# One GNN kernel: the first attention's scores ahead of the node values' line, and the sort's gathered rows put back six steps later

## The diff under test

In the attention, the scores leave `products` and become a piece of their own, which stands directly behind `turn_rows`; the node values' line and h follow it. Their waits are the same ones as before, each ahead of its own matmuls. In the sort, step b of counting puts block b - 6 (before: b - 3). Behind counting SP first issues the placing steps 0 and 1 without taking rows back, then puts the last six blocks (before: three), then for each of the four slots waits for its puts and takes its block back, and goes on with placing step 2.

```diff
--- before.py
+++ after.py
@@ -415,21 +415,26 @@
             def counting(b, s, turn):
                 beside(load_x, 0, False)(b, s, turn)
                 beside(store_x, 3, False)(b, s, turn)
-                if b >= 3:
-                    put_rows_by(b - 3)
+                if b >= 6:
+                    put_rows_by(b - 6)
 
             def placing(b, s, turn):
                 two_slots(load_keys)(b, s, turn)
-                take_rows_back(b, s, turn)
+                if b >= 4:
+                    take_rows_back(b, s, turn)
                 beside(load_x, 0, True)(b, s, turn)
                 beside(store_x, 3, True)(b, s, turn)
 
             all_blocks(EDGE_BLOCKS, counting, 4)
-            for b in range(EDGE_BLOCKS - 3, EDGE_BLOCKS):
+            for b in range(2):
+                placing(b, b, 0)
+            for b in range(EDGE_BLOCKS - 6, EDGE_BLOCKS):
                 put_rows_by(b)
-            for q in range(4):
-                sp.wait_ge(put_by[q], 16 * len(range(q, EDGE_BLOCKS, 4)))
-            all_blocks(EDGE_BLOCKS, placing, 4)
+            for b in range(4):
+                sp.wait_ge(put_by[b], 16 * len(range(b, EDGE_BLOCKS, 4)))
+                take_rows_back(b, b, 0)
+            for b in range(2, EDGE_BLOCKS):
+                placing(b, b % 4, b // 4)
             finish_nodes(store_x, 3)
             for q in range(4):
                 sp.wait_ge(stored[q], 32 * len(range(q, NODE_BLOCKS, 4)))
@@ -959,6 +964,13 @@
                     ins = pe.transpose(p_d[:, j * P:(j + 1) * P], xd_rows[:, b % RING, j * XA:j * XA + D], k.ident[:, :])
                 ins.then_inc(rows_turned, 1)
 
+            def scores(b, s, turn):
+                pe.wait_ge(x_ready, b + 1)
+                if later(b, 1):
+                    pe.wait_ge(leaky_done, b)
+                pe.matmul(p_z[:, :], k.W["attLW"], xs[:, s % 2, :], start=True, stop=False)
+                pe.matmul(p_z[:, :], k.W["attRW"], xd[:, s % 2, :], start=False, stop=True).then_inc(z_done, 1)
+
             def products(b, s, turn):
                 if later(b, 1):
                     pe.wait_ge(asum_done, b)
@@ -966,16 +978,11 @@
                     ins = pe.matmul(p_nv[:, j * P:(j + 1) * P], xd_rows[:, b % RING, j * XA + D:j * XA + D + 1].to_broadcast([P, P]), k.ident[:, :],
                                     start=True, stop=True)
                 ins.then_inc(nv_done, 1)
-                pe.wait_ge(x_ready, b + 1)
-                if later(b, 1):
-                    pe.wait_ge(leaky_done, b)
-                pe.matmul(p_z[:, :], k.W["attLW"], xs[:, s % 2, :], start=True, stop=False)
-                pe.matmul(p_z[:, :], k.W["attRW"], xd[:, s % 2, :], start=False, stop=True).then_inc(z_done, 1)
                 if later(b, 1):
                     pe.wait_ge(osum_done, b)
                 pe.matmul(p_h[:, :], k.W["W0T"], xd[:, s % 2, :], start=True, stop=True).then_inc(h_done, 1)
 
-            edge_steps([(2, turn_out), (0, turn_rows), (0, products)])
+            edge_steps([(2, turn_out), (0, turn_rows), (0, scores), (0, products)])
 
         @block.scalar
         def _(act):
```

## The computation

```
h     = (x @ W.T).reshape(n, heads, hid)
alpha = al[row] + ar[col]                    # al, ar: h times the two halves of att
alpha = where(alpha >= 0, alpha, 0.2 * alpha)
alpha = exp(alpha) * pos[col][:, None]       # pos: one value per node, here node_vec
rowsum = segment_sum(alpha, row)
out   = segment_sum((alpha / rowsum[row]) * h[col], row)
x     = layernorm(x + out)
```

## Baseline

| | |
|---|---|
| median of three runs | 6339.99 us (6339.12 to 6340.11) |
| profiled execution | 6338.38 us, span 6336.3 us |
| mean granted TensorE clock | 0.866 |
| busy, whole span | PE 69%, DVE 65%, ACT 47%, POOL 67% |
| counting: first to last gather of the sort | 32.9 to 308.9 us |
| placing: first to last scatter of the sort | 330.5 to 836.8 us |
| first attention: first transposes to last scatter | 887.5 to 1568.7 us |

### Its profile

The page is one execution under the profiler, slowest core; times in us unless marked ns, Lnnn a source line. Parts: engine busy times, 40 slices in busy tenths (PEclk is TensorE's granted clock), DMA queues, the critical chain, the costliest instruction groups (busy, mean ns, idle before and its releaser), DMA issues. The chain is left out here.

```text
span 6336.3 us, 85098 instructions
## 1 busy us (share of the span) xinstructions
PE 4354.1 (69%) x18381; PEld 2628.2 (41%) x18381; DVE 4129.0 (65%) x12945; ACT 2956.7 (47%) x6519; POOL 4251.0 (67%) x4626
## 2 busy tenths in 40 slices
PE   4578846665888788555888879999766566655520
PEld 1134424443555455333555544444444344434410
DVE  7799945655544566697887858888622244445568
ACT  2366634444444344476333338888533233322247
POOL 6767745554777777534777756666577777777766
PEclk7599967776999899899999989999888788888975
DMA  6776666663776788798333322323366588878989
GB/s 194 228 185 183 183 177 192 193 196 112 222 209 200 261 278 279 270 371 289 89 89 85 85 62 98 104 99 103 117 181 181 160 272 252 255 258 298 303 287 337
DMA packets 941671, 1257.41 MB, mean 198 GB/s; under 512 B 151661, under 2 KB 532920, under 8 KB 941272
## 3 DMA queue, kind: packets, MB, share of 16 engines
q1 hardware_dynamic: 789796, 992.72, 48.8%
q0 software_dynamic: 122304, 258.33, 13.4%
q10 hardware_dynamic: 29222, 2.38, 0.4%
HBM read 775.81 MB, written 477.69 MB: 198 GB/s over the span
## 5 line engine op out<-in xcount | busy, mean ns | idle before, releaser
L1147 POOL DMA_INDIRECT sage_rows<-pair,at_other x392 | 392.7, 1002 | 142.9 <-issue 139.5
L1246 PE MATMUL sage_p_m<-sage_ut,all_w 128*128 128x512 f32 x588 | 367.2, 711 | 151.4 <-DVE sage_ot L1357 147.3
L1155 POOL DMA_INDIRECT pair<-sage_y,at_pair x392 | 387.9, 990 | 119.4 <-issue 117.9
L1281 ACT ACTIVATE sage_ut<-sage_p_t 128x512 f32<-128x512 f32 x294 | 176.9, 602 | 512.0 <-PE sage_p_t L1232 507.7
L2035 PE MATMUL ffn_p_h<-ffn_xt,Wf 128*128 128x512 f32 x784 | 402.5, 596 | 3.0 <-ACT ffn_xt L2065 3.0
L2043 PE MATMUL ffn_p_f<-ffn_hidden,Wf 128*128 128x512 f32 x784 | 399.8, 592 | 0.0
L1357 DVE TENSOR_SCALAR sage_ot<-sage_p_m,vec 128x512 f32<-128x512 f32 x196 | 146.3, 747 | 338.5 <-PE sage_p_m L1246 335.1
L899 POOL DMA_INDIRECT x<-layer_y,at_end x196 | 191.7, 978 | 251.6 <-ACT layer_y L987 203.8
L2072 ACT ACTIVATE ffn_hidden<-ffn_p_h,vec 128x512 f32<-128x512 f32 x392 | 268.4, 685 | 143.5 <-PE ffn_p_h L2035 143.5
L1345 DVE SCALAR_TENSOR_TENSOR conv_prod<-conv_p_m,vec,conv_gate 128x512 f32<-128x512 f32 x196 | 146.9, 750 | 258.4 <-ACT conv_gate L1287 142.0
L1947 POOL TENSOR_TENSOR ffn_rstd<-ffn_shifted,neg_half 128x4 f32<-128x4 f32 x294 | 297.1, 1010 | 23.1
(11 more groups left out here) (329 smaller groups left out, 14639.3 us busy)
## 6 DMA issues: line engine op xcount, KB each, us to landing
sage_a<-pair SPq DMA_DIRECT2D x196, 512.0 KB, 6.9
pair<-layer_zeros SPq DMA_DIRECT2D x98, 512.0 KB
conv_a<-pair SPq DMA_DIRECT2D x98, 512.0 KB
pair<-sage_yo SPq DMA_DIRECT2D x196, 256.0 KB
sage_same<-same SPq DMA_DIRECT2D x147, 256.0 KB, 6.4
rows_with_vec<-sort_xv SPq DMA_DIRECT2D x97, 264.0 KB
x<-sort_xn SPq DMA_DIRECT2D x98, 256.0 KB
sort_key_row<-keys SPq DMA_DIRECT2D x98, 256.0 KB
```

The lines of the kernel that those rows point to most:

```text
L1147: pool.indirect_dma_start(out=rows[:, b % RING, j * W:(j + 1) * W], out_offset=None, in_=source[0:NPAD, :], in_offset=bass.IndirectOffsetO ...
L1155: pool.indirect_dma_start(out=ends[:, :], out_offset=bass.IndirectOffsetOnAxis(ap=at_ends[:, t:t + 1], axis=0), in_=y[:, b % 4, j * D:(j + ...
L1246: pe.matmul(p_m[0][:, :], k.W[f"fc{node[1]}1"] if gated else node[1], ut[:, q % 4, :], start=True, stop=True).then_inc(m0_done, 1)
```

## Measured

Run time went down by 2.5%.

The changed kernel takes 6183.6 us (median of four runs, 6178.3 to 6186.3) against 6339.6 before: a ratio of 0.9752, interval 0.974 to 0.9765, 156 us less. The forecast was 6209, range 6165 to 6255. The gain is there and larger than forecast by 25 us.

The account below looks back on a forecast made before the run. It took the attention to be a loop of waits, with DVE's scores held by the first scan, 13.63 us a block. At 10.9 over 48 blocks the gain is 131, the sort 0: 6338.4 - 131 = 6207, median 6209, range 6165 to 6255.

Parts of the forecast that it names:

- the ring through x: Attention: PE's order from x through scores, node values' line and h back to x; 11.6 us a block at the lower clock.
- blocks of two kinds: Attention: neither 10.2 (never low, or hidden) nor 11.6 (low in scores and line) likely in all blocks; middle 10.9 taken.
- The scores leave DVE's way: Attention: scores no longer wait for the previous block's first scan, so DVE's 4.42 us wait for them goes.
- The durations of the walk: Attention block, higher clock: h to inv 2.34, statistics 3.21, add_up 3.77, x ready 6.08 us after h starts.
- DVE's chain at the higher level: Attention: 0.36 + 2.34 + 3.21 + 3.77 gives a period of 9.68 us a block with TensorE's clock high.
- Which level: Attention: whether TensorE's clock falls in the remaining 2.9 us gap; ends 10.2 and 11.6 us a block, middle 10.9 taken.
- POOL's floor: Attention: POOL's four gathers and four scatters with issue need 10.19 us a block, so the period is at least 10.2.
- The rival at POOL's floor: Attention: POOL's work sets 10.2 us in every block, gain 165, total 6175 us; chance 0.15.
- Each block low in scores and line: Attention: scores and node values' line at half clock in every block, 11.6 us each, gain 97, total 6243; chance 0.20.
- The sort gives 0: Sort: early placing wins 13 us in the pause, the late first put costs 14; bounds 13 gained, 10 lost.
- the wait of gather 47: Sort: POOL's gather 47 needs put 43, in time by 1 or late by up to 6 us; 0.8 taken off.
- DMA counts nothing: Attention: DMA rises from 185 to 231 GB/s, share 0.60 to 0.75; no time counted for it.

Follow-up runs that it names:

- the last block above: One block of the changed kernel with three extra matmuls per block ahead of the scores and one of four first-attention gathers left out; 6143.6 us.
- the sort put together otherwise: Changed kernel, sort's puts again three steps behind loads, keys and x of placings 0 and 1 before last puts, store waiting for ACT behind rows; 6164.7 us.

## Review

### Why the prediction came out as it did

The mechanism was right: the wait for the scan goes, and the ring through x that the prediction worked out is the one that closes. What a block costs with the clock low was sized too large, and blocks of two kinds, from which the middle was taken, did not come.

- *The scores leave DVE's way.* Right: 0.24 of wait instead of 4.42, PE's main wait on ACT ahead of the scores, the granted clock between 0.6 and 0.95 (0.83).
- *The durations of the walk.* h to inv 2.34: measured 1110.85 to 1113.19 = 2.34. Statistics 3.21: 3.22, from 1113.19 to the block's add_up at 1116.41. x at H + 6.08: 6.08 to the hundredth. DVE's chain at the higher level, 9.68: 9.47 where it could be seen, in the last block above. There h starts 0.06 after the scan (1113.64 to 1113.70), where 0.36 was taken for wake-up and weights, and h to inv is 2.44 (1113.70 to 1116.14).
- *Which level.* This is the step that failed. With scores and line at the lower level the prediction had h again at H + 11.55: 6.08 + 0.35 for weights + 3.41 for the scores + 1.7 for the line. It held neither end for likely in all blocks and took 10.9, the middle between this end (11.6) and POOL's floor (10.2). The blocks do not differ: nearly all intervals are 10.24, and the mean clock of 0.83 fits a fall in every block. In the block above the same sum is 6.08 + 0.05 + 3.22 + 0.89: 0.05 lies between x and the scores where 0.35 was taken, the scores are not low to their end, and the line, at the high level, takes half of the 1.7. A low block was priced 1.3 us too dear, and the middle 0.66. Over the stage, with its mean of 10.27, the term was 0.63 x 48 = 30 us too dear; the stage gained 159.5 where 131 was forecast, 28.5 more, and the sort's 1.6 and the spread of executions bring the medians to 25. The period lies outside the 10.4 to 11.3 a block to which the forecast gave 0.54. That the time lies in the range is in part luck: the lower end was put there for POOL's floor, which is not what sets 10.24.
- *The rival at POOL's floor (6175, chance 0.15)* was nearest in number, and wrong in its reason: without a quarter of POOL's gathers the period stays. That 10.24 stands so close to 10.19 is a coincidence; the experiments tell them apart, the profile of the changed kernel alone doesn't.
- *Each block low in scores and line (6243)* was nearest in its mechanism: the clock fell in an idle stretch of 2.95 us, as the mean of 0.83 has it in every block, but rose again inside the scores. The Trainium skill's "TensorE: Matmul & The Clock Gate", section "HAM oscillation — how this bites in real kernels", says that a loop with a wait per tile can fall to the half clock in every wait. The trace agrees, with 0.91 in that stretch and 0.56 in the scores behind it. Filling the stretch took the fall away but for the stalls (0.98).
- *The sort gives 0.* Right in the sum (ratio 1.0001): gather 4 forecast for 71.6 and seen at 71.61, places ready at 312 (314 at the latest). Of its parts the wait of gather 47 was taken too lightly: "in time by 1, or late by up to 6", with 0.8 taken off, and seen 4.82 late; a wait of POOL for a put near 310 was even named as a sign of being wrong. The end of the gathers came 3 later than sized (324.8 against 322), the rows taken back took 3.9, not 3.0, and the first scatter 333.4, not 329.7.
- *DMA counts nothing.* Right: the share rose to 0.79 and no transfer is waited for in the steady block.

What stays open: in the new order the period is 10.24 in nearly every interval with the fall and 9.47 without it (and without a stall), in all profiles of this document. In the block above the clock goes down and up once, and its mean of 0.83 over the whole stretch fits the same fall in nearly every block, in step with the loop. The same 10.24 stands in the attention's half alone, with the sort put together otherwise, and with a quarter of POOL's gathers left out. What holds the two in step, and so fixes how much of the scores is low, was not tried.

### What to carry to other kernels

Where TensorE's granted clock falls in an idle stretch inside a loop of waits, price the loop at both levels before blaming the order of work: here the kernel before had most of the gain (125 of 156 us) in the level alone, and extra matmuls in the gap fetched it without touching a dependency. And the price of a fallen clock is read from the rows in which it is low, here the scores alone, not from the whole block. The longer lag in the sort's ring won at the end and lost the same at the start; what has to go early (loads) can be moved without what must not go late (the first put). A period that equals some engine's total work is no proof that this engine sets it: take some of that work away and see.

### What the runs showed that was not expected

A loop can run faster than its slowest engine's work per block for many blocks: 9.47 us a block against POOL's 10.19, on a lead of the gathers that shrank from 14.8 us at block 6 to 2.2 at block 24, until the first stall and then one every six to eight blocks. And 4.46 us of extra matmuls per block, a third of the old period, cost nothing and saved 2.7 us.
